# Value projection moved into the prologue, weights loaded three rows to a partition, output-weight chunks packed by GpSimd

**Profile.** The page is one execution under the profiler, slowest core; times in us unless marked ns, Lnnn a source line. Parts: engine busy times, 40 slices in busy tenths (PEclk is TensorE's granted clock), DMA queues, the critical chain, the costliest instruction groups (busy, mean ns, idle before and its releaser), DMA issues.

```text
span 554.2 us, 8459 instructions
## 1 busy us (share of the span) xinstructions
PE 539.1 (97%) x3111; PEld 469.3 (85%) x3111; DVE 357.7 (65%) x701; ACT 265.4 (48%) x712; POOL 136.9 (25%) x199
## 2 busy tenths in 40 slices
PE   8988999999999999999999999999999999999997
PEld 7887988888988888988888988888888878888885
DVE  5875799977799976789966699768443423110112
ACT  3565377653477653477653486566243221111110
POOL 1010365542365542354531352310000000000000
PEclk9999999999999999999999999999999999999999
DMA  8986737876767876766653893531743102100001
GB/s 232 271 318 281 277 128 235 286 241 194 260 210 241 273 243 179 245 177 224 216 164 116 292 302 100 155 102 58 228 114 105 33 1 86 67 0 1 0 1 76
DMA packets 42454, 93.30 MB, mean 168 GB/s; under 512 B 4840, under 2 KB 15098, under 8 KB 41902
## 3 DMA queue, kind: packets, MB, share of 16 engines
q1 hardware_dynamic: 32510, 53.83, 30.1%
q10 hardware_dynamic: 6048, 22.02, 13.2%
q0 software_dynamic: 3856, 16.91, 9.2%
HBM read 73.75 MB, written 19.07 MB: 167 GB/s over the span
## 4 chain that ended last, share of the span: by engine, by line
PE 81%; DVE 10%; ACT 6%; DMA 2%; issue 1%; SPq 0%; ACTq 0%; DVEq 0%
PE ps_ring L1072 20%; PE ps_ring L1043 12%; PE ps_scores L1043 10%; PE ps_ring L1180 9%; PE ps_ring L1167 7%; PE ps_scores L1147 7%; PE ps_pt L1220 5%; PE ps_ring L1220 5%; PE ps_pt L1155 3%; ACT probs L663 2%; DVE pT L957 1%; PE ps_ring L1126 1%; DMA wo_scratch<-woT 1%; DMA xin<-in_ctx_dram 1%; ACT oT L652 1%; DVE negmax L907 1%
## 5 line engine op out<-in xcount | busy, mean ns | idle before, releaser
L533 POOL TENSOR_SCALAR probs<-probs,rsums 128x256 f32<-128x256 f32 x128 | 61.2, 493 | 97.9 <-DVE rsums L912 64.5
L1072 PE MATMUL ps_ring<-hT,wqT 128*128 128x256 f32 x576 | 76.9, 286 | 0.1
L1072 PEld LDWEIGHTS ps_ring<-hT,wqT 128*128 128x128 f32 x576 | 72.2, 191 | 1.9 <-DVE kT L768 0.6
L1180 PE MATMUL ps_ring<-woT,oT 128*128 128x512 f32 x288 | 71.4, 392 | 0.0
L1043 PE MATMUL ps_ring<-x2T,wgu 128*128 128x512 f32 (+1 forms) x288 | 68.0, 390 | 0.1
L554 POOL TENSOR_TENSOR dq_q<-dq_q,dq_t 128x688 f32<-128x688 f32 (+2 forms) x27 | 40.9, 1513 | 103.3 <-DVE dq_q L829 103.3
L1180 PEld LDWEIGHTS ps_ring<-woT,oT 128*128 128x128 f32 x288 | 53.4, 188 | 11.8
L1043 PEld LDWEIGHTS ps_ring<-x2T,wgu 128*128 128x128 f32 (+1 forms) x288 | 53.1, 186 | 11.9 <-DVE x2T L835 0.2
L663 ACT ACTIVATE probs<-ps_scores,negmax 128x256 f32<-128x256 f32 x128 | 58.3, 468 | 6.6 <-DVE negmax L907 6.4
L1043 PE MATMUL ps_scores<-x2T,wgu 128*128 128x512 f32 (+1 forms) x240 | 56.4, 390 | 0.0
L1167 PE MATMUL ps_ring<-pT,v_sb 128*96 128x512 f32 x192 | 50.3, 397 | 4.5 <-DVE pT L957 4.5
(11 more groups left out here) (117 smaller groups left out, 924.9 us busy)
## 6 DMA issues: line engine op xcount, KB each, us to landing
woT<-wo_scratch ACTq DMA_DIRECT2D x42, 512.0 KB, 4.6
wo_scratch<-woT SPq DMA_DIRECT2D x4, 1536.0 KB, 6.3
wgu_scratch<-dq_q SPq DMA_DIRECT2D x16, 344.0 KB, 4.4
st_gu<-wgu_scratch SPq DMA_DIRECT2D x20, 256.0 KB, 4.3
wo_raw<-in_L_xattn_Wo_dram SPq DMA_DIRECT2D x1, 3072.0 KB, 18.9
dq_q<-_L_ffn_gate_qweight_dram SPq DMA_DIRECT2D x8, 344.0 KB, 5.9
dq_q<-in_L_ffn_up_qweight_dram SPq DMA_DIRECT2D x8, 344.0 KB, 4.9
dq_q<-_L_ffn_down_qweight_dram SPq DMA_DIRECT2D x10, 256.0 KB, 3.5
```

What stands on the lines that cost most here:

```text
L533: op = nc.gpsimd.tensor_scalar(probs[:, u % 2, h], probs[:, u % 2, h], rsums[:, u % 2, h:h + 1], 1.0, ALU.mult, ALU.mult)
L1072: op = nc.tensor.matmul(dst, stationary(a, c), moving(b, c), start=(c == 0 and n == 0), stop=(c == DC - 1 and n == len(PASSES) - 1))
L1180: op = nc.tensor.matmul(bank, oT[:, u % 2, pa, j], woT[u // 2 % 2][:, j, pb], start=(j == 0 and n == 0), stop=(j == QT - 1 and n == len(PA ...
```

**Timings so far.**

- time, median of three: 556.8 us
- profiled execution: 556.05 us, span 554.2 us
- TensorE (PE) busy: 539.1 us, 97% of the span
- VectorE (DVE) busy: 357.7 us, 65%
- ScalarE (ACT) busy: 265.4 us, 48%
- GpSimd (POOL) busy: 136.9 us, 25%
- chain that ended last: PE 81%, DVE 10%, ACT 6%, DMA 2%
- granted TensorE clock, mean: 0.997

**Task.**

```python
x = x + tanh(g_xattn[0]) * xattn(layernorm(x), ctx, Wq, Wk, Wv, Wo)   # x, ctx: (8, 128, 512)
x = x + tanh(g_ffn[0])   * ffn(layernorm(x), gate, up, down)

def xattn(latents, context, Wq, Wk, Wv, Wo):     # 16 query heads, 4 key/value heads, head size 96
    hidden = concatenate([context, latents], axis=1)          # 256 rows per batch entry
    q, k, v = latents @ Wq.T, hidden @ Wk.T, hidden @ Wv.T    # Wq (1536, 512), Wk and Wv (384, 512)
    attn = softmax(q k^T / sqrt(96))
    return (attn @ v) @ Wo.T                                  # Wo (512, 1536)

def ffn(x, gate, up, down):    # 4-bit weights with scales and zeros, 512 -> 1376 -> 512
    return (silu(x @ Wg) * (x @ Wu)) @ Wd
```

**Change tried.** The four value projections of the first pair move from its start into the prologue, which now begins with the contexts (`H2`, `H3`) and `Wv`; the first pair gets a list of steps of its own (`FIRST_STEPS`). `Wq`, `Wk` and `Wv` are loaded with three neighbouring rows to a partition, in one transfer each (four for `Wq`), and the evacuations of `k` and `q` put the columns in their places with two instructions in place of one. GpSimd copies head chunks of `Wo` so that each `o` job has 4 transposes and not 8 (48 in all, 80 before). Identity transposes that fill the start go from 14 + 24 to 8 + 10. `Wo` is loaded ahead of the scale tables; the next x and contexts and the first raw 4-bit block are loaded after the stores of the turned output weight.

```diff
 PRO_STEPS = """
-    i10 l a k0 i6 H2 H3 H0 H1 k1 i8 z K0 k2 y Z q0 K1 q1 K2 q2 Q0.0 v0 Q0.1 v1 Q0.2 v2 q3 S8 q4 q5 Q1.0 E8 R8
-    q6 q7 Q1.1 q8 q9 S9 q10 q11 E9 o6 o7 o8 t Q1.2 o9 o10 o11 o0 o1 o2 o3 o4 o5""".split()
+    H2 i8 v0 v1 v2 i2 H3 l V2 a V3 H0 H1 k0 k1 k2 z V0 y q0 q1 V1 Z q2 q3 K0 q4 q5 K1 q6 q7 K2 q8 Q0.0 o6 Q0.1 o7 Q0.2
+    o8 S8 o9 q9 E8 R8 o10 q10 q11 S9 o11 E9 o0 o1 o2 t o3 o4 o5 Q1.0 Q1.1 Q1.2""".split()
+FIRST_STEPS = """
+    R1
+    P0 Q2.0 S2 D0 O0 E2 R2 Q2.1
+    P1 Q2.2 S3 D1 O1 E3 Y0 R3 L
+    P2 Q3.0 Q3.1 S4 D2 O2 E4 Y1 R4 A
...
-WARM_UP = 14
+WARM_UP = 8
...
-            for m in range(2):
-                sp.dma_start(xin[:, m], x[m]).then_inc(x_first[m], 16)
-            load_wk(0)
-            sp.dma_start(xin[:, 2], ctx[0]).then_inc(ctx_first, 16)
-            sp.dma_start(xin[:, 3], ctx[1]).then_inc(ctx_in, 16)
-            load_wk(1)
-            load_wk(2)
+            sp.dma_start(xin[:, 2], ctx[0]).then_inc(ctx_first, 16)
+            sp.dma_start(wv_raw[:], Wv.rearrange("(p t) d -> p t d", t=QT)).then_inc(wv_in, 16)
+            sp.dma_start(xin[:, 3], ctx[1]).then_inc(ctx_in, 16)
+            for m in range(2):
+                sp.dma_start(xin[:, m], x[m]).then_inc(x_first[m], 16)
+            sp.dma_start(wk_raw[:], Wk.rearrange("(p t) d -> p t d", t=QT)).then_inc(wk_in, 16)
...
+                rows = Wq[kv * GROUP * HD:(kv + 1) * GROUP * HD]
+                sp.dma_start(wq_raw[:, kv * QT:(kv + 1) * QT], rows.rearrange("(p t) d -> p t d", t=QT)).then_inc(wq_in[kv], 16)
+            sp.dma_start(wo_raw[:], Wo.rearrange("(b p) e -> p b e", p=P)).then_inc(wo_in, 16)
             (scale tables, as before)
-            sp.dma_start(wo_raw[:], Wo.rearrange("(b p) e -> p b e", p=P)).then_inc(wo_in, 16)
...
-            sp.wait_ge(ring_full, pro.done("H1"))
-            load_next_x(0)
-            load_next_ctx(0)
...
-            raw_block(0)
             raw_block(1)
             for kv, stored in ((2, wo_stored[0]), (3, wo_stored[1]), (0, wo_there[0]), (1, wo_there[1])):
                 store_wo(kv, stored)
+            raw_block(0)
+            load_next_x(0)
+            load_next_ctx(0)
...
+            def pack_wo(kv):
+                at = kv * GROUP * HD
+                head3 = at + QT * HD
+                nc.gpsimd.tensor_copy(wo_packed[:, kv, :, 0:HD], wo_raw[:, :, at + HD:at + 2 * HD])
+                nc.gpsimd.tensor_copy(wo_packed[:, kv, :, HD:P], wo_raw[:, :, head3 + TAIL_OF[1] * TAIL:head3 + (TAIL_OF[1] + 1) * TAIL]).then_inc(wo_moved, 1)
+                pool.wait_ge(wo_moved, 2 * (kv + 2) % (2 * KV) + 1)
+                nc.gpsimd.tensor_copy(wo_raw[:, :, at + HD:at + P], wo_raw[:, :, head3 + TAIL_OF[0] * TAIL:head3 + (TAIL_OF[0] + 1) * TAIL]).then_inc(wo_moved, 1)
+            pool.wait_ge(ring_full, Ring(-1).done("H1"))
+            pool.wait_ge(wo_in, 16)
+            for kv in (2, 3, 0, 1):
+                pack_wo(kv)
...
+                    elif job[0] in "kq":      # ScalarE; VectorE subtracts in the same two pieces
+                        nc.scalar.activation(tail_cols(wT, HIGH, g, t), tile[:, :, QT], ACT.Copy)
+                        nc.scalar.activation(heads_cols(wT, HIGH, g, t), tile[:, :, 0:QT], ACT.Copy).then_inc(ring_high, 1)
...
-                        pe.wait_ge(wo_in, 16)
-                        for b in range(DC):
-                            (a transpose of 128 columns and, for two of three jobs, one of 96)
+                        pe.wait_ge(wo_moved, 2 * (kv + 2) % (2 * KV) + 2)
+                        for b in range(DC):
+                            op = nc.tensor.transpose(bank[:, b * P:(b + 1) * P], blocks[b], ident[:])
```

More of the change, by code:

```diff
@@ L70 @@
 PRO_STEPS = """
-    i10 l a k0 i6 H2 H3 H0 H1 k1 i8 z K0 k2 y Z q0 K1 q1 K2 q2 Q0.0 v0 Q0.1 v1 Q0.2 v2 q3 S8 q4 q5 Q1.0 E8 R8
-    q6 q7 Q1.1 q8 q9 S9 q10 q11 E9 o6 o7 o8 t Q1.2 o9 o10 o11 o0 o1 o2 o3 o4 o5""".split()
+    H2 i8 v0 v1 v2 i2 H3 l V2 a V3 H0 H1 k0 k1 k2 z V0 y q0 q1 V1 Z q2 q3 K0 q4 q5 K1 q6 q7 K2 q8 Q0.0 o6 Q0.1 o7 Q0.2
[5 more added lines that the diff above has]
+    P2 Q3.0 Q3.1 S4 D2 O2 E4 Y1 R4 A
+    P3 Q3.2 H0 S5 D3 O3 E5 Y2 R5
+    P4 H1 H2 S6 H3 D4 O4 E6 Y3 R6
+    P5 Q0.0 Q0.1 S7 D5 O5 E7 Y4 R7 Q0.2
+    P6 K0 K1 D6 K2 O6 P7 Y5 O7 D7 S8 Y6 Q1.0 E8 Q1.1 Y7 R8 Q1.2 S9 E9""".split()
 PAIR_STEPS = """
@@ L92 @@
 GU_EARLY = 2
-WARM_UP = 14
+WARM_UP = 8
 W_EARLY = 2
 def steps_of(i):
-    return PRO_STEPS if i < 0 else LAST_STEPS if i == PAIRS - 1 else PAIR_STEPS
+    return PRO_STEPS if i < 0 else FIRST_STEPS if i == 0 else LAST_STEPS if i == PAIRS - 1 else PAIR_STEPS
 def ring_jobs(steps):
@@ L206, in build @@
         k3T = sbuf(att, "k3T", [P, 2, 512], F32R)
-        qT = [sbuf(att, f"qT{n}", [P, 2, QT, 2 * TOK], F32R) for n in range(2)]
-        q3T = [sbuf(att, f"q3T{n}", [P, 2, 2 * TOK], F32R) for n in range(2)]
-        probs = sbuf(att, "probs", [P, 2, GROUP, 256])
+        qT, q3T = [], []
+        for n in range(2):
+            qT.append(sbuf(att, f"qT{n}", [P, 2, QT, 2 * TOK], F32R))
+            q3T.append(sbuf(att, f"q3T{n}", [P, 2, 2 * TOK], F32R))
+            if n == 0:
+                probs = sbuf(att, "probs", [P, 2, GROUP, 256])
         pT = sbuf(att, "pT", [P, 2, 2, 512], F32R)
         oT = sbuf(att, "oT", [P, 2, 2, QT, TOK], F32R)
+        dq_q = sbuf(att, "dq_q", [P, 2, NB], I32)
         v_sb = sbuf(att, "v_sb", [P, 2, 4, KV * HD], F32R)
@@ L215, in build @@
         dq_t = sbuf(att, "dq_t", [P, 2, 2 * NB])
-        dq_q = sbuf(att, "dq_q", [P, 2, NB], I32)
         gidx_f = probs[0:2 * DC + NT, 0, 0, 0:P]
@@ L229, in build @@
         with ExitStack() as before:
[L231 to L234, removed]
+            to_kT = 2 * DC * (HEADS + 2 * KV) * HD + 2 * DC * 4 * P + 4 * D
+            sbuf(before, "room_before_kT", [P, to_kT])
+            wk_raw = sbuf(before, "wk_raw", [P, QT, D])
+            wv_raw = sbuf(before, "wv_raw", [P, QT, D])
+            to_qT1 = 2 * 512 + 2 * (QT + 1) * 2 * TOK + 2 * GROUP * 256
+            sbuf(before, "room_before_qT1", [P, to_qT1])
             wo_raw = sbuf(before, "wo_raw", [P, DC, HEADS * HD])
+            to_woT = 2 * (QT + 1) * 2 * TOK + 4 * 512 + 4 * QT * TOK + 2 * NB + 8 * KV * HD
+            sbuf(before, "room_before_woT", [P, to_woT - DC * HEADS * HD])
             wq_raw = sbuf(before, "wq_raw", [P, KV * QT, D])
-            wv_raw = sbuf(before, "wv_raw", [P, QT, D])
-            wk_raw = sbuf(before, "wk_raw", [P, QT, D])
+        with ExitStack() as turning:
+            sbuf(turning, "room_before_xin", [P, to_kT - 4 * D])
+            wo_packed = sbuf(turning, "wo_packed", [P, KV, DC, P])
         with ExitStack() as early:
@@ L271, in build @@
         wv_in, wo_in = sem("wv_in"), sem("wo_in")
-        wk_in = [sem(f"wk_in{j}") for j in range(QT)]
+        wk_in = sem("wk_in")
         wq_in = [sem(f"wq_in{kv}") for kv in range(KV)]
+        wo_moved = sem("wo_moved")
         small_in, gates_in = sem("small_in"), sem("gates_in")
@@ L331, in x2T_cols, with by_head, heads_cols, tail_cols @@
             return x2T[m // 4][:, part, :, m % 4 * P:(m % 4 + 1) * P]
+        def by_head(bank):
+            return bank.rearrange("p (c b i) -> p c b i", c=DC, b=GROUP)
+        def heads_cols(wT, part, group, t):
+            at = group * QT * P
+            return wT[:, part, :, at:at + QT * P].rearrange("p c (b n) -> p c b n", b=QT)[:, :, :, t * TAIL:(t + 1) * TAIL]
+        def tail_cols(wT, part, group, t):
+            at = group * QT * P + t * P + HD
+            return wT[:, part, :, at:at + TAIL]
+        def v_cols(part, t):
+            return wvT[:, part].rearrange("p c (n t) -> p c n t", t=QT)[:, :, :, t]
         def in_rows(src, i):
@@ L339, in _ @@
         def _(sp):
-            def load_wk(j):
-                sp.dma_start(wk_raw[0:HD, j], Wk[j * HD:(j + 1) * HD]).then_inc(wk_in[j], 16)
-                sp.dma_start(wk_raw[HD:P, j], Wk[QT * HD + j * TAIL:QT * HD + (j + 1) * TAIL]).then_inc(wk_in[j], 16)
+            sp.dma_start(xin[:, 2], ctx[0]).then_inc(ctx_first, 16)
+            sp.dma_start(wv_raw[:], Wv.rearrange("(p t) d -> p t d", t=QT)).then_inc(wv_in, 16)
+            sp.dma_start(xin[:, 3], ctx[1]).then_inc(ctx_in, 16)
             for m in range(2):
                 sp.dma_start(xin[:, m], x[m]).then_inc(x_first[m], 16)
-            load_wk(0)
-            sp.dma_start(xin[:, 2], ctx[0]).then_inc(ctx_first, 16)
-            sp.dma_start(xin[:, 3], ctx[1]).then_inc(ctx_in, 16)
-            load_wk(1)
-            load_wk(2)
+            sp.dma_start(wk_raw[:], Wk.rearrange("(p t) d -> p t d", t=QT)).then_inc(wk_in, 16)
             sp.wait_ge(gi_chain, 1)
@@ L359, in _ @@
             for m, name in enumerate(("gate", "up")):
-                sp.dma_start(dq_q[m * ZROWS:(m + 1) * ZROWS, 0, 0:NB // PACK],
+                sp.dma_start(dq_q[m * ZROWS:(m + 1) * ZROWS, 1, 0:NB // PACK],
                              quant[name][2].rearrange("g (b n) -> (g b) n", b=ZB)).then_inc(zraw_in, 16)
```

(51 more changed lines are left out.)

**Effect.** Run time went up by 0.98%.

The kernel after took 561.03 us (median, 560.43 to 563.6), against 556.37 us for the kernel before beside it: a ratio of 1.0098, with a 95% interval of 1.0073 to 1.0123. The forecast was 547.5 us; the change made the kernel slower. The profiled span grew from 554.2 to 558.6 us, while TensorE's busy time fell from 539.1 to 536.4 us.

The account below looks back on a forecast made before the run. TensorE was taken as the limit from 70 us, with transfers and then evacuations binding the stretch before the first transposes of probabilities. 10.8 us gained there less about 1.5 us of new waits gave 556.8 - 9.3 = 547.5 us, range 542.5 to 552.5.

Parts of the forecast that it names:

- Early transfers bind the first stretch: Up to the first transposes of probabilities (63.27 us): bound by transfers early (DMA share 0.90 from 5.90 us), then evacuations through four banks.
- Wo came some 8 us sooner: Prologue loads: larger pieces and no early loads of the next pair should bring Wo some 8 us sooner.
- The prologue ends 10.8 us sooner: First transposes of probabilities: forecast near 52.5 us instead of 63.27 us, 10.8 us earlier.
- the 32 transposes: Prologue, turning of Wo: 32 transposes removed at about 0.11 us each, 3.5 us saved.
- My 43 us of TensorE work and 42.4 us of VectorE work: Work left before the first transposes of probabilities; with 5 us of waits and a start at 4.5 us, the point near 52.5 us.
- The wait for the store goes away: Prologue: the 2.27 us wait for the store of a turned Wo tile is removed, its place filled by other jobs.
- The low clock in that stretch goes away: After the store wait: about 1.5 us of low clock removed, as 48 value matmuls took 9.64 us where 8.1 would do.
- Second evacuation instructions cost 2.7 us: VectorE in the prologue: a second evacuation instruction for each of 15 k and q jobs, about 0.18 us each, 2.7 us added.
- 1.5 us for new waits in the first pair: First pair: about 1.5 us lost to new waits, as its raw 4-bit block and next x land after the stores.
- a stand at the raw 4-bit block: First pair: late Wo, copies and stores make VectorE wait there, giving back 10.8 us, time 559 us; slower had chance 0.04.

**Why the prediction was wrong.**

**The main cause.** The change was slower because its gain in the prologue (the turning of the weights and the first projections, up to the first transposes of probabilities) stayed small and the first pair of batch entries, behind it, lost more than that. The value projections, moved ahead of the probabilities, had covered the gather of the first 4-bit block's scales and zeros: before, it was issued at 57.97 us, took 7.6 us and was used at 69.28 us. Without them the gather was issued at 63.31 us, took 7.4 us, and VectorE stood 3.58 us for it. The gather was no slower; its cover was gone. TensorE stood 3.95 us for an evacuation that came behind this on VectorE, and then ran at a granted clock of 0.57 for 5.79 us. From second to third transposes of probabilities the kernel took 13.65 us instead of 7.87. With nothing changed but the gather and its indices put ahead of the prologue's probabilities, that stretch took 7.92 us and the kernel 557.47 us instead of 561.03. Against the kernel before beside it, the loss fell from 0.98% to 0.31% (0.21 to 0.41%), so the gather was some two thirds to three quarters of it. By the trace of that kernel the rest is there because the prologue gave so little, and a wait for the next pair's normalised x took that back: TensorE stood 1.71 us for it.

**Early transfers bind the first stretch: wrong.** I read the DMA share of 0.90 in the prologue of the kernel before as a limit. The waits of the kernel before (its view of waits, from 0 to 64 us) name a load only twice on TensorE's side:

```profile
PEld ps_ring L1126 <- DMA xin<-in_ctx_dram: 0.3, 1, 0.3
...
PEld ps_ring L1101 <- DMA wk_raw<-in_L_xattn_Wk_dram: 0.2, 1, 0.2
```

Wo came some 8 us sooner, as forecast, most of it because it was issued sooner: the first copy of it began at 26.07 us, when it had landed (issued at 7.89, 18.0 us on the way), and before it had landed near 34 us (issued at 15.27, 18.9 us on the way) for use at 40.04 us. Nobody had been waiting. From 30 to 35 us the queues moved nothing, and the prologue was hardly faster.

**The prologue ends 10.8 us sooner: wrong, it was 2.8.** Three terms give the 2.8. Behind the prologue, 9.48 us of value projections went away (53.79 to 63.27 us before). From the first key projection to the prologue's end it took 37.80 us instead of 42.70, 4.90 us less; here lie the 32 transposes, forecast at 3.5 us. But the first key projection began at 22.67 us, not 11.09: 11.58 us later, as the value projections and the first q jobs (transposes of Wq) now stand ahead of it and x is loaded and normalised behind contexts and Wv. With the projections alone put back behind the prologue, TensorE stood 5.72 us for the normalised x and the kernel took 566.21 us; with x loaded and normalised first as well, 560.54 us. So the projections filled time that the new order of loads and steps had itself opened, and could not be counted as gain on top. My 43 us of TensorE work and 42.4 us of VectorE work were no estimate of the length either: from its first transpose to the first transposes of probabilities the prologue took 57.02 us, 14 us above the larger of the two and not 5. Some 5.4 us of that is work that I had not counted: TensorE was busy for 48.40 us there (VectorE for 39.84). The other 8.6 us TensorE stood, and what ended its waits was each time an instruction of VectorE or ScalarE.

**The wait for the store goes away: wrong, one such wait stayed.** TensorE still stood 1.93 us among the last transposes of Wo and 1.07 us right behind them. ScalarE's timeline tells what each was:

```profile
52.16 1.58 ACT L639 ACTIVATE woT<-ps_ring 128x512 fp32r<-128x512 f32 x3
...
56.12 1.57 ACT L639 ACTIVATE woT<-ps_ring 128x512 fp32r<-128x512 f32 x3 [2.29 <-DMA wo_scratch<-woT]
```

The first was not a wait for a store: ScalarE came to these evacuations at 52.16 us, straight from the exponentials of the second score unit. The second was: ScalarE stood 2.29 us for the store that went out at 50.94 us. The jobs meant as filler, the projections of the second query group, came behind the transposes, not between, and filled only part of it. With the last turned tile ahead of that store evacuated nearly 2 us sooner (at 49.07 us, not 50.91) the kernel took 563.5 us, no gain.

**The low clock in that stretch goes away: so in the profiled execution, by luck.** From 50.94 to 60.47 us the granted clock was 1.00, where from 40.04 to 63.27 us it had been 0.93 in the mean. But the stand of 1.93 us was still there, and in the profiled execution of the kernel with the early gather the clock fell right behind the same stand (1.92 us), to 0.68 in the mean from 55 to 60 us. The term of 1.5 us was too large as well: at a granted clock of 1.00 the value projections took 8.32 us when they were put back behind the prologue, against 9.48 us before, 1.16 us less. And the low clock came back elsewhere: after the stand in the first pair six attention products took 2.85 us, where those of the kernel before took 1.61. The Trainium skill, in "TensorE: Matmul & The Clock Gate", Part 1, says that idleness halves this engine's clock and renewed activity restores it; the trace agrees, with 0.57 from 74.88 to 80.67 us and 1.00 from there on.

**Second evacuation instructions cost 2.7 us: too dear.** The two pieces of a q job (the evacuation of one turned tile of Wq) took VectorE 0.74 us from first start to last end (36.05 to 36.79), one piece before 0.68: 0.06 us more for each job, not 0.18, as the second begins while the first ends; for the 15 jobs that is some 0.9 us.

**1.5 us for new waits in the first pair: wrong in size, and in what is waited for.** From the prologue's end to the end of the span 7.2 us were lost (4.4 us more span, and the 2.8 us gained before). I had named a stand at the raw 4-bit block as the way to a slower kernel, at 559 us, and gave slower a chance of 0.04; but I tied it to a late Wo and slow copies, and Wo was early and the twelve copies were done by 30.3 us. For the raw block VectorE waited 0.79 us. What it waited for was the gather, 3.58 us. Issued at 31.11 us, ahead of the prologue's probabilities and with the queues nearly idle, the same gather landed in 4.6 us. Behind 1 MB of next x and contexts it took 7.4 us, and with that 1 MB loaded later 4.8 us; but then x came late by 2.88 us, and the kernel took 560.81 us, as long as with the change as it was. The Trainium skill, in "DMA: Bandwidth & Descriptors", in the section on the anatomy of a DMA of the gpsimd path, gives 2.0 us and the bytes at 436 GB/s for one such transfer; for these 704 KB (five such gathers moved 3.52 MB) that is an estimate of 3.6 us, below all three measured times, and the measurements decide.

**Left over.** Between the fourth and fifth transposes of probabilities another 0.7 us went, with a wait of 0.50 us for the next pair's normalised x, which has its steps later in the first pair than before; with the gather early, that wait was 1.71 us and the stretch 1.9 us longer than before. I did not run a kernel with the normalisation moved. Why a given order of steps makes the prologue so much longer than its busiest engine was bounded by these runs, not settled: the old order with the new weights took 567.24 us, 6.7 us more than the new one with the same loads.

**What to carry to other kernels.**

Before work is moved off the front of a stage, look at what runs in its shadow: list the transfers issued just ahead of it and when their data is first used, and issue those earlier in the same change. A full DMA queue is a limit only if the chain or the waits of the consuming engine name it. And when work is said to fill idle time, see whether the idle time was there before or is opened by the rest of the change.

**What the runs showed of the hardware that I had not expected.**

The gather of 704 KB took 4.6 us with the queues nearly idle and 7.4 us behind other transfers, so its slack has to be planned from the crowded figure. Two neighbouring VectorE instructions of 128 and 384 elements cost only 0.06 us more than one of 512. A stand of 3.95 us cost TensorE more than itself: the next attention products and the output products behind them took 5.79 us up to the next transposes of probabilities, at a granted clock of 0.57, where they had taken 3.53 us before.
